# Gate and up as seven block products in place of eight, weights dequantised once into DRAM, down as a separate phase

## The diff under test

1. Dequantisation. All gate and up weights are dequantised once, in 48 units (128 rows by 896 or 960 columns), 21 of them during the q, k, v phase and 27 during the first three chunks of attention, and stored to DRAM (`w_in`) as float32 in tiles of 128x128. GpSimd issues the load of the packed weights, the gather of scales and zero points and the store, VectorE does three operations on each unit. There are three buffers.
2. Gate and up. For each of 21 tiles of 128 columns and each half, [gate up] is a matrix of 2x2 blocks (A11, A21 gate; A12, A22 up, split over the 1024 inputs), and so are the tokens. Seven products of blocks (Winograd's form of Strassen's) stand in place of eight; each has 4 k tiles, 512 tokens and three passes. GpSimd makes four sums of weight blocks per tile, VectorE five sums of results. The sums of token blocks are made by GpSimd from the layer norm's output and go through DRAM (`xe_scratch`); seven blocks of tokens per half are turned. The shared 64+64 columns are made by four products. `h` goes to DRAM (`hs`).
3. Down. Its weights are dequantised once, to DRAM, during the second half of gate and up. Then a phase of its own goes over 8 groups (4 of 512 tokens by 2 of 512 columns); each sums all 22 k tiles in PSUM, and `h` is read from DRAM 6 tiles ahead and split anew in each of the two column groups.
4. The phases after q, k, v stand in one block, and the loops are written out (before: hardware loops, `Fori`).

```diff
-        @block.tensor   # phase_mlp, for each half and each of 11 pairs
-                for w, ready in ((0, gate_ready), (1, up_ready)):
-                    for j in range(1 if last else 2):
-                        for c in range(HC):
-                            product(w, j, c, ready, 4 * w + HC * j + c)
...
-                for t in range(HTT):
...
-                        for j in range(2):
...
-                            mm = three_pass(pe, ps[:, bank, :], (h_hi[rows, j, toks], h_lo[rows, j, toks]),
-                                            (dn_hi[rows, j, cols], dn_lo[rows, j, cols]), j == 0, j == 1)
-                        mm.then_inc(down_ready, 1)
+class Dequant:
+    def load(self, pool, u):
...
+        if u >= 3:
+            pool.wait_ge(self.stored[s], 16 * (u // 3))
...
+        pool.dma_start(self.q[s][:, 0:width], src.unsqueeze(1).to_broadcast([P // PACK, PACK, width])
+                       ).then_inc(self.q_in[s], 16)
+    def mask(self, dve, u):      # then centre (- zero point) and scale, each a pass over the unit
...
+        dve.tensor_scalar(self.q[s][:, 0:width], self.q[s][:, 0:width], self.keep["shift"][:, 0:1], 15,
+                          ALU.logical_shift_right, ALU.bitwise_and).then_inc(self.masked, 1)
+    def store(self, pool, u):
...
+        pool.wait_ge(self.scaled, u + 1)
+        val = self.q[s].bitcast(F32)
+        pool.dma_start(self.d["w_in"][cut * 7:cut * 7 + 7, :, w, k, :].rearrange("j p n -> p j n"),
+                       val[:, 0:WIDE].rearrange("p (j n) -> p j n", n=P)).then_inc(self.stored[s], 16)
@@ phase_qkv, VectorE
+                for u in units:          # 3 in the first chunk, 6 in the others
+                    dq.mask(dve, u)
+                    dq.centre(dve, u)
+                    dq.scale(dve, u)
                 for f in range(4):
                     dve.wait_ge(qkhi_done, 4 * c + f + 1)
@@ attention, VectorE, after each of the 16 steps k and each of the 4 score tiles
+                elif c < CHUNKS - 1:
+                    fill()               # in turn: mask of one unit; centre and scale of another
+class GateUp:
+    def block_hi(self, act, n):          # three products ahead; block_lo on VectorE likewise
...
+        act.activation(self.s_hl[b % 4][:, 0, :, :], src, ACT.Copy).then_inc(self.shi_done, 1)
+    def tensor(self, pe):
+        for n in range(PRODUCTS):        # 2 * (7 * 21 + 4)
+            name, h, jj = product(n)     # P5 P2 P7 P1' P6' P4 P3, ' of the next tile
+            for tc in turns_at(n):
+                self.turn(pe, tc)
...
+            hl, tok = self.s_hl[block_of(n) % 4], self.tok[TAKES[name]]
+            opens = name in ("P1", "P6", "P5", "R1", "R3")
+            for i in range(QUAD):
+                mm = three_pass(pe, ps[:, bank, :], (hl[:, 0, i, :], hl[:, 1, i, :]), (tok[:, 0, i, :], tok[:, 1, i, :]),
+                                opens and i == 0, i == QUAD - 1, chained=True)
+            mm.then_inc(self.ready, 1)
+class Down:
+    def tensor(self, pe):
...
+        for g in range(GROUPS):
+            for k in range(SLOTS - TAIL if g == GROUPS - 1 else SLOTS):
+                pe.wait_ge(self.hlo_done, g * SLOTS + k + 1)
+                pe.wait_ge(self.wlo_done, SLOTS * (g // CHUNKS) + k + 1)
...
+                for t in range(TT):
+                    mm = cell(g, k, t)   # three_pass into bank 4 * (g % 2) + t
```

More of the change, by code:

```diff
@@ L41 @@
 HALVES = TOKENS // HALF
[L42 to L45, removed]
+QUAD = KT // 2
+TILES = INTER // P
 REST = INTER % P
-assert 0 < REST <= P // 2 and (INTER - REST) // P % 2
-INTER_PAD = PAIRS * PAIR
+SLOTS = TILES + 1
+assert REST == P // 2
+CUTS = 3
+WIDE = TILES // CUTS * P
+ROW = WIDE + REST
+ROW_IN = ROW + ROW // 2
+ROW_DOWN = HID + HID // 2
 GROUPS_IN = HID // 128
 GROUPS_DOWN = INTER // 128
[L51 to L56, removed]
+UNITS = CUTS * 2 * KT
+EARLY_UNITS = 21
+assert WIDE * CUTS + REST == INTER
 SBUF_FIRST = 16512
@@ L85, in wait @@
         self.eng.wait_ge(self.sem, self.value)
[L88 to L109, removed]
@@ L172, in form_rows @@
     def form_rows(dve, step):
-        for name, groups, stride in (("gate", GROUPS_IN, BLOCKS), ("up", GROUPS_IN, BLOCKS), ("down", GROUPS_DOWN, 1)):
-            g, out = g_idx[name], keep["row_" + name]
+        for w, (name, groups) in enumerate((("gate", GROUPS_IN), ("up", GROUPS_IN), ("down", GROUPS_DOWN))):
+            g = g_idx[name]
             a, b = gi_a[:, 0:g.shape[1]], gi_b[:, 0:g.shape[1]]
[L177 to L183, removed]
+            step.mark(dve.tensor_copy(a, g[:, :]))
+            step.wait()
+            step.mark(dve.tensor_scalar(b, a, 0.0, float(groups), ALU.is_lt, ALU.mult))
+            step.wait()
+            step.mark(dve.tensor_tensor(b, a, b, ALU.add))
+            step.wait()
+            step.mark(dve.tensor_scalar(a, b, 0.0, float(groups - 1), ALU.max, ALU.min))
+            step.wait()
+            if name == "down":
+                ins = dve.tensor_scalar(keep["idx_dn"][:, :], a, 1.0, None, ALU.mult)
+            else:
+                for cut in range(CUTS):
+                    col = (w * CUTS + cut) * KT
+                    ins = dve.tensor_scalar(keep["idx_in"][:, col:col + KT], a, float(CUTS), float(cut), ALU.mult, ALU.add)
+            step.mark(ins)
+            step.wait()
+        dve.sem_inc(rows_done, 1)
     with nc.Block() as block:
@@ L192, in _ @@
             sp.dma_start(bias_v[:, :], d["bias_v"].to_broadcast([P, HEAD])).then_inc(bias_in, 16)
-            def chunk(c, fetch):
-                if fetch:
+            sp.dma_start(keep["shift"][:, :], d["shift"]).then_inc(shift_in, 16)
+            for c in range(CHUNKS):
+                if c < CHUNKS - 1:
                     for k in range(KT):
@@ L233, in _ @@
                 pool.wait_ge(z_done, n + 1)
[L234 to L237, removed]
+                tab = d["table_" + name].rearrange("(g b) w -> g b w", b=CUTS)
+                src = zbf[name][0:GROUPS_IN, :].bitcast(F32)
+                for cut in range(CUTS):
+                    pool.dma_start(tab[:, cut, ROW:ROW_IN], src[:, WIDE // 2 * cut:WIDE // 2 * cut + ROW // 2]
+                                   ).then_inc(tab_out, 16)
             pool.wait_ge(z_done, 3)
@@ L240, in _ @@
                            ).then_inc(tab_out, 16)
-            pool.wait_ge(tab_out, 16 * 10)
+            pool.wait_ge(tab_out, 16 * 14)
+            pool.wait_ge(rows_done, 1)
+            for u in range(3):
+                dq.load(pool, u)
+            for u in range(2):
+                dq.gather(pool, u)
+            for u in range(EARLY_UNITS):
+                dq.store(pool, u)
+                if u >= 1 and u + 2 < EARLY_UNITS:
+                    dq.load(pool, u + 2)
+                if u + 2 < EARLY_UNITS:
+                    dq.gather(pool, u + 2)
+            dq.all_stored(pool, EARLY_UNITS)
         @block.scalar
@@ L295, in _ @@
             dve.wait_ge(bias_in, 32)
-            def chunk(c, fetch):
+            dve.wait_ge(shift_in, 16)
+            done = 0
+            for c in range(CHUNKS):
+                units = range(done, done + (EARLY_UNITS - 6 * (CHUNKS - 1) if c == 0 else 6))
+                done = units.stop
+                for u in units:
+                    dq.mask(dve, u)
+                    dq.centre(dve, u)
+                    dq.scale(dve, u)
                 for f in range(4):
@@ L316, in chunk @@
                     dve.wait_ge(vhi_done, TT * c + t + 1)
[L317 to L325, removed]
+                    dve.tensor_tensor(v_lo[:, c * TT + t, :], v_f32[:, t, :], v_hi[:, c * TT + t, :].bitcast(F32),
+                                      ALU.subtract).then_inc(vlo_done, 1)
+            assert done == EARLY_UNITS
         @block.tensor
         def _(pe):
-            with pe.Fori(0, CHUNKS) as c:
+            for c in range(CHUNKS):
                 for k in range(KT):
@@ L350, in _, with layer_norm_steps @@
                     mm.then_inc(x_used if k < KT - 1 else v_ready, 1)
[L353 removed]
+def layer_norm_steps(dve, x, stats, mv, step, var_done):
     for h in range(NH):
@@ L357, in layer_norm_steps @@
     step.mark(ins)
-    wait_apart(dve, keep, step.sem, step.value)
+    step.wait()
     dve.bn_aggr(mv, stats[:, :, :].rearrange("p h s -> p (h s)")).then_inc(var_done, 1)
@@ L1164, in x0_bank, with xe_load, xe_sums @@
-def x0_bank(k):
-    return (k + 4) % 8 if k < 8 else 4 + k % 4
-def x_bank(k):
-    return (4 * (k // 2) + 2 + k % 2) % 8
+    def xe_load(self, sp, n, tile):
+        s, h, t = n % 2, n // TT, n % TT
+        if n >= 2:
+            sp.wait_ge(self.xe_out[s], 32 * (n // 2))
+        for a in range(2):
+            sp.dma_start(tile[:, a, :], self.x1_tiles[h * 2 * TT + a * TT + t]).then_inc(self.xe_in[s], 16)
+    def xe_sums(self, pool, n, tile):
+        s = n % 2
+        b11, b21 = tile[:, 0, 0:BANK], tile[:, 0, BANK:HID]
+        b12, b22 = tile[:, 1, 0:BANK], tile[:, 1, BANK:HID]
```

(234 more changed lines are left out.)

1628 lines of the change are left out of this document (879 added, 749 removed).

## What the kernel has to compute

```python
qkv = x @ Wqkv + bqkv                        # 1024 -> 3*256
q, k, v = split(qkv)
attn = softmax(q @ k.T * 256 ** -0.5) @ v
x = layernorm(x + attn @ Wo + bo)
# W[k,n] = scales[g_idx[k],n] * (w4[k,n] - (z4[g_idx[k],n] + 1))
Wg, Wu, Wd = dequant(gate), dequant(up), dequant(down)   # 1024x2752, 1024x2752, 2752x1024
h = silu(x @ Wg) * (x @ Wu)
out = layernorm(x + h @ Wd)
```

## Baseline

| | us |
|---|---|
| median of 3 runs | 1877.47 |
| the profiled execution: span | 1874.5 |
| PE busy | 1835.3 (98%) |
| DVE busy | 1152.9 (62%) |
| ACT busy | 427.8 (23%) |
| POOL busy | 537.9 (29%) |

### Its profile

One profiled execution on the slowest core, in us unless ns is written; L12 is line 12 of the kernel. 1 busy time (PEld: TensorE's weight loads), 2 busy tenths in 40 slices (PEclk: granted clock), 3 DMA queues, 4 the chain that ended last, 5 costly groups with the idle time before them and its releaser, 6 DMA issues.

```text
span 1874.5 us, 23826 instructions
## 1 busy us (share of the span) xinstructions
PE 1835.3 (98%) x8352; PEld 1512.3 (81%) x8352; DVE 1152.9 (62%) x1706; ACT 427.8 (23%) x563; POOL 537.9 (29%) x611
## 2 busy tenths in 40 slices
PE   8997999989999999999999999999999999999997
PEld 7886888877888888888888877888888888888884
DVE  7223555458765675566567668856765665676565
ACT  4223234244111112111211124111111112111112
POOL 2003031146313422331342233434223313322302
PEclk9998999999999999999999999999999999999999
DMA  6215022057323332331233233723323312332302
GB/s 230 75 67 163 0 113 112 0 227 253 110 71 92 109 93 75 109 100 67 91 112 97 74 121 140 278 92 109 95 74 108 100 67 90 112 97 76 102 20 90
DMA packets 61757, 197.37 MB, mean 105 GB/s; under 512 B 10597, under 2 KB 16704, under 8 KB 60704
## 3 DMA queue, kind: packets, MB, share of 16 engines
q0 software_dynamic: 29488, 104.31, 16.7%
q1 hardware_dynamic: 31808, 89.54, 14.5%
q10 hardware_dynamic: 432, 3.15, 0.5%
HBM read 175.84 MB, written 21.40 MB: 105 GB/s over the span
## 4 chain that ended last, share of the span: by engine, by line
PE 77%; DVE 1%; ACT 0%; POOL 0%; issue 0%; POOLq 0%; ACTq 0%; DVEq 0%
PE ps L99 26%; PE ps L101 25%; PE ps L100 25%; PE ps L108 1%; DVE c_x_lo L995 0%; DVE c_in_lo L985 0%; DVE c_stats L356 0%; ACT c_acc L960 0%; DVE c_acc L1022 0%; ACT c_x_hi L907 0%; POOL c_rstd L367 0%; POOLq L821 0%; POOL c_var_eps L364 0%; POOL c_neg_mean L365 0%; DVE c_mv L359 0%
## 5 line engine op out<-in xcount | busy, mean ns | idle before, releaser
L99 PE MATMUL ps<-c_x_hi,c_in_hi 128*128 128x512 f32 x1376 | 535.5, 389 | 0.0
L100 PE MATMUL ps<-c_x_lo,c_in_hi 128*128 128x512 f32 x1376 | 535.3, 389 | 0.0
L101 PE MATMUL ps<-c_x_hi,c_in_lo 128*128 128x512 f32 x1376 | 535.3, 389 | 0.0
L100 PEld LDWEIGHTS ps<-c_x_lo,c_in_hi 128*128 128x128 f32 x1376 | 258.3, 188 | 53.5
L101 PEld LDWEIGHTS ps<-c_x_hi,c_in_lo 128*128 128x128 f32 x1376 | 258.3, 188 | 53.5
L99 PEld LDWEIGHTS ps<-c_x_hi,c_in_hi 128*128 128x128 f32 x1376 | 258.4, 188 | 53.5
L734 POOL DMA_INDIRECT f_sz<-table_gate,f_cur_in x176 | 192.8, 1095 | 319.5 <-DVE f_wt L764 277.9
L99 PE MATMUL ps<-c_dn_hi,c_h_hi 128*128 128x512 f32 x704 | 280.4, 398 | 0.0
L100 PE MATMUL ps<-c_dn_lo,c_h_hi 128*128 128x512 f32 x704 | 274.1, 389 | 0.0
L101 PE MATMUL ps<-c_dn_hi,c_h_lo 128*128 128x512 f32 x704 | 274.0, 389 | 0.0
L1006 DVE TENSOR_TENSOR f_silu<-f_silu,ps 128x512 f32<-128x512 f32 (+1 forms) x88 | 60.4, 686 | 316.9 <-PE ps L101 304.2
(11 more groups left out here) (131 smaller groups left out, 2012.2 us busy)
## 6 DMA issues: line engine op xcount, KB each, us to landing
f_q_dn<-q_down SPq DMA_DIRECT2D x44, 512.0 KB, 4.4
a_x_f<-xT SPq DMA_DIRECT2D x32, 256.0 KB, 5.1
b_x<-x SPq DMA_DIRECT2D x16, 512.0 KB, 5.8
x_scratch<-b_x SPq DMA_DIRECT2D x16, 512.0 KB, 2.7
c_acc<-x_scratch SPq DMA_DIRECT2D x16, 512.0 KB, 8.7
out<-c_acc SPq DMA_DIRECT2D x16, 512.0 KB, 4.5
f_silu<-x_scratch SPq DMA_DIRECT2D x10, 512.0 KB, 3.2
q_scratch<-a_q_hl SPq DMA_DIRECT2D x4, 1024.0 KB, 3.9
```

Source lines behind the costliest of these rows:

```text
L99: pe.matmul(out, lhs[0], rhs[0], start=first, stop=False)
L100: pe.matmul(out, lhs[0], rhs[1], start=False, stop=False)
L101: return pe.matmul(out, lhs[1], rhs[0], start=False, stop=last)
```

## On the chip

The kernel now needs 7.6% more time.

The kernel takes 2021.34 us (median of 4 runs, 2017.96 to 2021.71), against 1877.18 us before, measured beside it: a ratio of 1.0764 (95% interval 1.0748 to 1.0779). It is 144 us slower, where 94 us faster was predicted. The profiled execution has a span of 2019.1 us.

A forecast was written before the change was run, and what follows sets the result against it. TensorE was taken to bound the kernel: 1877 us, less 114 for fewer matmuls, plus 13 for transposes, plus 12 for stalls, less 5 for a shorter wait before the MLP, gave 1783 us, range 1766 to 1830.

The forecast's parts named there:

- Gate and up with seven products for eight: In gate and up, 504 fewer matmuls of 0.227 us take 114 us off TensorE's path; 96 added transposes cost 13 us.
- VectorE, ScalarE and GpSimd would keep pace: In gate and up, VectorE needs about 14 us per tile against TensorE's 19; GpSimd and ScalarE should keep pace too.
- a shorter wait between attention and MLP: Between attention and MLP, the wait should shrink by some 8 us.
- Where the units of dequantisation go: In q, k, v and attention, a unit costs 2.9 us of VectorE work, putting both stages near the limit.
- 12 us of stalls: Allowance for TensorE stalls in all, with q, k, v and attention near the limit from dequantisation.
- The prediction's case for a slower kernel: Stores in 512-byte pieces make 48 units take 576 us; gate and up start over 200 us late; 1990 us; chance 0.08.

## Review

### Why the prediction was wrong

The main cause of the measured outcome, 144 us slower, is the order in which dequantisation was laid between the steps of attention. With one edit that only moves VectorE's mask of a unit next to the two other passes on it, the kernel went from 2021.3 to 1910.1 us. VectorE dequantises a unit of weights in three passes, mask, centre and scale. As written, the mask of unit u+2 stands before the scaling of unit u+1, but its load is issued by GpSimd only after unit u is scaled and its store issued; so where units follow each other in the steps of attention, each puts a whole load (5.7 us), its issue and the passes in line, a ring of 11.1 us, where two steps took TensorE 3.7 us before. Behind these passes in VectorE's queue stand the low parts of the attention weights (each operand is split into a high and a low part), and TensorE waited 134 us for them.

- **Gate and up with seven products for eight: right, in mechanism and size.** The prediction took 504 matmuls of 0.227 us off the path (114 us) and put 96 transposes back (13 us), 101 us net. From the first product to the end of the kernel the time fell from 1444.5 to 1345.2 us, 99 us, and TensorE was busy for 827 of 828 us in gate and up. That VectorE, ScalarE and GpSimd would keep pace there was right. The further 8 us that a shorter wait between attention and MLP was to give (the sum took 5 of them, without saying why) did not show: TensorE idled about 9 us there before, and 8.4 us for tokens after.
- **Where the units of dequantisation go: this step failed.** The prediction saw that 48 units would be put into q, k, v and attention, but priced a unit as VectorE work (2.9 us) against VectorE's free time, called both stages near the limit, and allowed 12 us of stalls, though its own figures put 2.1 us of VectorE work beside an attention step of 1.9. The two stages took 244 us more: 48 in q, k, v and 196 in attention. VectorE had the time: in attention it was busy for 213 us of 485. What it lacked was data, in a fixed order that could do nothing else meanwhile; it idled for 207 us before masks. The prediction named the load, the gather and the store through three buffers and never laid them end to end with the order of the two instruction streams.
- **GpSimd's work ahead of the loads: not foreseen.** Four bias adds (9.2 us) and a wait for their input (6.3 us) stood before the next store and load, twice; each time TensorE paused for 23 to 24 us. With the adds spread between later units the kernel took 1980.1 us, 41 less. The two repairs of order together took 1895.5 us: 126 of the 144 us above the kernel before, and 67 us too much in attention are left.
- **What a pause costs beside itself: left out.** In attention the granted clock was 0.80 on average, against 0.98, the lower of the two levels (1.2 and 2.4 GHz) being granted after pauses: behind one of 4.4 us the matmuls followed each other at 0.43 us, later at 0.23. 1246 instructions were busy for 307 us, where 1268 were for 260. So by estimate (307 less 260) about 47 of the 196 us are slower work, and the rest is waits.
- **The prediction's case for a slower kernel: near the number by luck, wrong mechanism.** It gave 8% to all 48 units taking 12 us each because GpSimd issues each store in pieces of 512 bytes, and 1990 us for it. In q, k, v a unit took 6.9 us; in the steps of attention it took 11.1, but the store's issue takes 1.0 us and it lands in 4.0 (median), and the ring through the load does not wait for that (in attention GpSimd waited once for a store to land, 1.1 us). With the store as it was and only the mask moved, a unit took 5.3 to 6.1 us.
- **In q, k, v the volume itself counted.** With the VectorE passes left out the phase still ended at 180.3 us (194.7 with them, 146.5 before the change), the DMA engines full in parts of it and TensorE waiting 36.3 us for the last transfers. So transfers alone account for 34 of the 48 us; in the changed kernel the DMA engines were busy for 0.85 of the first 175 us, against 0.35 before. With the gathers of scales and zero points left out after the first two, 45% of a unit's bytes here (720 of 1616 KB), the phase shrank to 171.5 us, with the loads left out to 178.7. That those bytes did it and not also the time a unit waits for its own gather or load is likely, not shown.

What stays open: how the 67 us that attention keeps after both repairs divide between loads that still land late (VectorE waits 32 us for them), VectorE's fuller order, the transfers (DMA engines busy for 0.72 of it) and the late layer norm scalars of the last chunk. And no run left dequantisation out altogether, so that the kernel would then take about 430 + 1345 = 1775 us is an estimate from the two starts, not shown.

### What to carry to other kernels

When work is slipped between the instructions of a stage that had slack, price it by its ring, not by its sum: write down which instruction issues the load, what that one waits for in its own queue, and which instruction of the consumer comes next; by this case's ring more buffers would not help where the load is issued behind the work that it should run beside (no run here changed their number). An engine that issues transfers in order should have no long work or wait ahead of them. A stage that TensorE fills needs the check most, as its pauses were paid in clock too: 0.80 in attention, for 0.98.

### What the runs showed of the hardware

VectorE's operations with two inputs in SBUF got slower beside GpSimd's adds. Groups by form of the changed kernel (busy, mean ns): the low part of a weight block, from SBUF, with 512 columns, beside an operation on as many columns with one input in PSUM.
```profile
L986 DVE TENSOR_TENSOR c_s<-c_wf,c_s 128x512 fp32r<-128x512 f32 x130 | 120.5, 927 | 68.9 <-ACT c_s L980 66.5
...
L1255 DVE TENSOR_TENSOR c_u<-c_p1s,ps 128x512 f32<-128x512 f32 x42 | 28.8, 687 | 19.1 <-PE ps L85 17.6
```
These are 927 ns on average against 687. Averages mix cases, and single instructions show it better: from 904.89 us, with GpSimd idle, this low part took 0.69 us; from 912.68, beside an add of GpSimd's over 512 columns, 1.78; and the operation with one input in PSUM took 0.69 from 911.93, also beside such an add. The longest case is one scaling of 896 columns and a bias add of GpSimd's:
```profile
212.27 3.00 POOL L578 TENSOR_TENSOR b_x<-b_x,b_bo 128x1024 f32<-128x1024 f32 x1 [0.56 <-DMA b_x<-x]
213.05 3.17 DVE L148 TENSOR_TENSOR d_q<-d_q,d_sz 128x896 f32<-128x896 f32 x1
```
The scaling took 3.17 us where the median is 1.09, the add 3.00 for 2.39. The Trainium skill ("GPSIMD Engine Reference", Specifications) says that GpSimd shares its SBUF interfaces with VectorE, and that they contend when VectorE has two inputs in SBUF; the trace agrees. In gate and up VectorE had the room (TensorE was busy for 827 of 828 us), so it cost nothing that shows there.
